# Third layer of a graph network: the sum with x leaves GpSimd and is split over two VectorE instructions

## The chip, the core and the metric

One core of one Trainium2 chip runs the whole kernel. The metric is the device time of one execution in microseconds (us). The engines are TensorE (PE, with its weight loads as PEld), VectorE (DVE), ScalarE (ACT), GpSimd (POOL) and SyncE (SP, which issues most of the transfers).

## What is computed

Sixty-four graphs of 128 nodes with 256 features go through three layers of masked attention and a two-matrix feed-forward block, each half closed by a layer norm; at the end the input x is added once more.

```python
h = jnp.maximum(_layernorm(x, axis=-1), 0.0)
x = x + _L0_gnn_ref(h, adj, attn_w, attn_b, W1, b1, W2, b2, g1, beta1, g2, beta2)
# in _L0_gnn_ref, for each of three layers:
    attn = softmax(where(mask, leaky(si + sj + attn_b[l]), -inf))
    agg = jnp.einsum('bij,bjd->bid', attn, x)
    h = layernorm(x + agg, g1[l], beta1[l])                              # LN1
    ff = gelu(h @ W1[l] + b1[l]) @ W2[l] + b2[l]
    x = layernorm(h + ff, g2[l], beta2[l])                               # LN2
```

## The kernel before

The 64 graphs are 16 groups of four graphs (512 tokens), and three layers of 16 groups make 48 steps. The features of all groups stay in `xs`. A step n runs the feed-forward block of its group in eight chunks c of 128 hidden units: TensorE makes `U` with W1 (six matmuls, L921), ScalarE turns U into `G` and its rounded copy `Ghi` with two gelu instructions (L491, L493), the remainder `Glo = G - Ghi` is made by VectorE (L661) for chunks 1 to 6 and by GpSimd (L362) for chunks 0 and 7, and TensorE adds the chunk into `F` with W2 (twelve matmuls, L946), two chunks behind W1. U and G have two buffers each, so the gelu of chunk 7 waits for the Glo of chunk 5, and W1 of chunk 2 waits for the gelu of chunk 0.

The attention of later groups and the LN2 of the group before are laid between the chunks of a step. Every engine has its own hand-written order, the same in each step; `c` below is the chunk after whose Glo the piece stands in VectorE's order:

- c = 1 to 3: `residual2` adds h to F, `statistics2` and `aggregate2` give mean and variance of the group before; then the LN1 work of the next group.
- c = 4: `reciprocal` (L633), `centre2` (four instructions, one per graph, L700: `(F - mean) * gamma` into xs, F being in PSUM), then `finish2` (four instructions, L708: `xs * rs2 + beta`, both tensors in SBUF). `rs2` comes from GpSimd.
- c = 5: `mask_scores` (L618), c = 6: `leaky_max` (L625 leaky, then L628, which makes `negm`), for the group three steps ahead.

ScalarE runs the four `exps` (L420) of that group after the two gelu instructions of chunk 7; they need negm. The gelu of chunk 0 of the next step stands behind them, with a table load on each side. GpSimd's order within a step is: Glo of chunk 0, the LN1 factors, the LN2 factors (L324, L326), the two `Hlo` of the next group (L357), in the third layer `output` (L379), then Glo of chunk 7.

`output(n, g)` waits for all of finish2 (`x_done`) and for the group's x in `xin` (`s_xin`), and adds xin to xs with one 128x1024 instruction; its semaphore `o_ready` lets SyncE load the next x into xin and store the finished group. xin is one buffer. The last group is handled behind the steps: there VectorE already adds beta to xin (L845), and the last LN2 instruction adds that sum (L869).

In the third layer the steps i = 1 to 12 are in a hardware loop; i = 0 and 13 to 15 are written out. `output` for the group before runs in steps i = 1 to 15.

Of the kernel before, what the change touches and what calls it, by code (L numbers as in the profile page):

```python
# [15 lines left out]
GPI = 4  # L16
# [8 lines left out]
def gnn_kernel(nc, x, adj, attn_w, attn_b, W1, b1, W2, b2, g1, beta1, g2, beta2, out):  # L25
# [19 lines left out]
    L, _, HID = W1.shape  # L45
    assert N == P and D % P == 0 and HID % P == 0 and B % GPI == 0
    ITEMS = B // GPI
# [7 lines left out]
    with ExitStack() as ctx:  # L55
        def sb(name, shape, dt=F32):
            return ctx.enter_context(nc.sbuf_tensor(name, shape, dt))
# [4 lines left out]
        def sem(name):  # L62
            return ctx.enter_context(nc.semaphore(name))


        xs = sb("xs", [P, ITEMS, GPI, D])
# [15 lines left out]
        xin = sb("xin", [P, GPI, D])  # L82
# [48 lines left out]
        s_xin = sem("s_xin")  # L131
# [38 lines left out]
        xb_ready = sem("xb_ready")  # L170
# [5 lines left out]
        f_free = sem("f_free")  # L176
        rs2_steps = sem("rs2_steps")
        x_done = sem("x_done")
        o_ready = sem("o_ready")

        x_g = x.rearrange("(i q) n d -> i n q d", q=GPI)
        out_g = out.rearrange("(i q) n d -> i n q d", q=GPI)
# [2 lines left out]
        G2, BE2, G1, CB, B2 = 2, 3, 4, 5, 6  # L185

        def row(l, j):

            return rows[:, l % 2, j, :]

        def row4(l, j):

            return rows[:, l % 2, j, :].unsqueeze(1).broadcast_to([P, GPI, D])
# [17 lines left out]
        def at(l, i, off):  # L211

            n = l * ITEMS + i + off
            if isinstance(n, int) and not 0 <= n < STEPS:
                return None
            return n

        def group(l, i, off):
            return (i + off) % ITEMS if isinstance(i, int) else i + off

        def layer(l, i, off):
            return (l * ITEMS + i + off) // ITEMS if isinstance(i, int) else l

        def input_group(l, i, off):

            return i + off if l == 0 and (not isinstance(i, int) or i + off < ITEMS) else None
# [24 lines left out]
        @block.sync  # L251
        def _(sp):
            def load(n):

                if not (isinstance(n, int) and n == 0):
                    sp.wait_ge(x0_done, GPI * n)
                    sp.wait_ge(mask_done, n)
                sp.dma_start(xin[:, :, :], x_g[n, :, :, :]).then_inc(s_xin, 16)
                sp.dma_start(adjin[:, :, :], adj_g[n, :, :, :]).then_inc(s_adj, 16)

            load(0)
            def load_aw(l, done):

                sp.dma_start(rows[:, l % 2, 0:2, :].rearrange("p a d -> p (a d)"),
                             attn_w[l].partition_broadcast(P)).then_inc(done, 16)

            def load_rows(l, done):

                for j, src in ((G2, g2), (BE2, beta2), (G1, g1), (CB, beta1), (B2, b2)):
                    sp.dma_start(row(l, j), src[l].partition_broadcast(P)).then_inc(done, 16)  # L270

            load_aw(0, s_const)
            sp.dma_start(ab[:, :], attn_b.partition_broadcast(P)).then_inc(s_const, 16)
            sp.dma_start(W1raw[:, :, :], W1[0].rearrange("(k p) f -> p k f", p=P)).then_inc(s_w1raw, 16)
            sp.dma_start(W2raw[:, :, :], W2[0].rearrange("(c p) d -> p c d", p=P)).then_inc(s_w2raw, 16)
            load(1)
            for dst, src in ((g1c, g1), (be1c, beta1), (b1c, b1)):
                sp.dma_start(dst[:, :, :], src.rearrange("l (k p) -> p l k", p=P),
                             allow_slow_non_contiguous=True).then_inc(s_const2, 16)
            load_rows(0, s_rows)  # L280
            load_aw(1, s_rows)
            load_rows(1, s_rows)
            with sp.Fori(2, ITEMS) as n:
                load(n)

            def load_weights(l):

                sp.wait_ge(w1_ready, KH * l)
                sp.wait_ge(w2_ready, KH * l)
                sp.dma_start(W1raw[:, :, :], W1[l].rearrange("(k p) f -> p k f", p=P)).then_inc(s_w1raw, 16)  # L290
                sp.dma_start(W2raw[:, :, :], W2[l].rearrange("(c p) d -> p c d", p=P)).then_inc(s_w2raw, 16)

            load_weights(1)
            sp.wait_ge(x_done, GPI * ITEMS)
            load_aw(2, s_rows2)
            load_rows(2, s_rows2)
            load_weights(2)

            sp.wait_ge(x0_done, GPI * ITEMS)
            sp.dma_start(xin[:, :, :], x_g[0, :, :, :]).then_inc(s_xin, 16)  # L300
            with sp.Fori(0, ITEMS - 1) as g:
                sp.wait_ge(o_ready, g + 1)
                sp.dma_start(xin[:, :, :], x_g[g + 1, :, :, :]).then_inc(s_xin, 16)
                sp.dma_start(out_g[g, :, :, :], xs[:, g, :, :]).then_inc(s_out, 16)
            for q in range(0, GPI, 2):
                sp.wait_ge(x_done, GPI * (STEPS - 1) + q + 1)
                sp.dma_start(out_g[ITEMS - 1, :, q, :], xs[:, ITEMS - 1, q, :]).then_inc(s_out, 16)
            sp.wait_ge(s_out, 16 * (ITEMS - 1 + GPI))
# [3 lines left out]
        def _(pool):  # L312
# [47 lines left out]
            def split_g(n, c):  # L360
                pool.wait_ge(gelu_done, 2 * (KH * n + c) + 2)
                nc.gpsimd.tensor_tensor(Glo[c % 4][:, :], G[:, c % 2, :], Ghi[c % 4][:, :].bitcast(F32),  # L362
                                        ALU.subtract).then_inc(glo_pool, 1)
# [8 lines left out]
            w2_lo(0, 3, KH)  # L372
            rstd(3, mv0, in_mv, ve0, rs0, in_rs)

            def output(n, g):

                pool.wait_ge(x_done, GPI * (n + 1))
                pool.wait_ge(s_xin, 16 * (ITEMS + g + 1))
                nc.gpsimd.tensor_tensor(xs[:, g, :, :], xs[:, g, :, :], xin[:, :, :], ALU.add).then_inc(o_ready, 1)  # L379

            def body(l, i, p):
                nxt, prev = at(l, i, 1), at(l, i, -1)
                split_g(at(l, i, 0), 0)
                if nxt is not None:
                    rstd1(nxt)
                if input_group(l, i, 4) is not None:
                    rstd(input_group(l, i, 4), mv0, in_mv, ve0, rs0, in_rs)
                if prev is not None:
                    rstd(prev, mv2, mv2_done, ve2, rs2, rs2_steps)
                if nxt is not None:  # L390
                    split_h(nxt, 1 - p)
                if prev is not None and layer(l, i, -1) == L - 1:
                    output(prev, group(l, i, -1))
                split_g(at(l, i, 0), KH - 1)

            steps(pool, body)
# [166 lines left out]
        def _(dve):  # L563
# [67 lines left out]
            def reciprocal(n):  # L631
                dve.wait_ge(exp_done, GPI * (n + 1))
                nc.vector.reciprocal(rden[:, :], den[:, :]).then_inc(rden_ready, 1)  # L633
# [62 lines left out]
            def centre2(n, g, p, l):  # L696

                for q in range(GPI):
                    dve.wait_ge(mv2_done, GPI * n + q + 1)
                    nc.vector.scalar_tensor_tensor(out=xs[:, g, q, :], in0=f_of(p, q), scalar=mv2[:, q, 0:1],  # L700
                                                   in1=row(l, G2), op0=ALU.subtract, op1=ALU.mult).then_inc(f_free, 1)

            def finish2(n, g, l):

                dve.wait_ge(rs2_steps, 2 * n + 2)
                for q in range(GPI):
                    dve.wait_ge(f_free, GPI * n + q + 1)
                    nc.vector.scalar_tensor_tensor(out=xs[:, g, q, :], in0=xs[:, g, q, :], scalar=rs2[:, q:q + 1],  # L708
                                                   in1=row(l, BE2), op0=ALU.mult, op1=ALU.add).then_inc(x_done, 1)

            def w1_lo(l, c0, c1):

# [52 lines left out]
            def body(l, i, p):  # L765
                n, nxt, far, last, prev = at(l, i, 0), at(l, i, 1), at(l, i, 2), at(l, i, 3), at(l, i, -1)
                new = input_group(l, i, 4)
                for c in range(KH):
# [48 lines left out]
                    if c == 4:  # L817
                        if far is not None:
                            reciprocal(far)
                        if prev is not None:  # L820
                            centre2(prev, group(l, i, -1), 1 - p, layer(l, i, -1))
                        if new is not None:
                            mask(new)
                        if prev is not None:
                            finish2(prev, group(l, i, -1), layer(l, i, -1))
# [12 lines left out]
                    if c == KH - 1:  # L838
                        if last_of_layer(l, i):
# [1 line left out]

            steps(dve, body)
            last = STEPS - 1
            dve.wait_ge(s_xin, 16 * 2 * ITEMS)
            nc.vector.tensor_tensor(xin[:, :, :], xin[:, :, :],  # L845
                                    row4(L - 1, BE2), ALU.add).then_inc(xb_ready, 1)
            lp = last % 2
            dve.wait_ge(hres_steps, 2 * STEPS)
            for b in range(BANKS):
# [7 lines left out]
                dve.wait_ge(bn2, GPI * last + (b + 1) * PER)  # L857
                for q in range(b * PER, (b + 1) * PER):
                    nc.vector.bn_aggr(mv2[:, q, :], st2[:, q, :]).then_inc(mv2_done, 1)
            dve.wait_ge(xb_ready, 1)  # L860
            for b in range(BANKS):
                for q in range(b * PER, (b + 1) * PER):
                    dve.wait_ge(mv2_done, GPI * last + q + 1)
                    nc.vector.scalar_tensor_tensor(out=xs[:, ITEMS - 1, q, :], in0=f_of(lp, q), scalar=mv2[:, q, 0:1],
                                                   in1=row(L - 1, G2), op0=ALU.subtract, op1=ALU.mult).then_inc(f_free, 1)
                dve.wait_ge(rs2_steps, 2 * last + 2 * b + 2)
                for q in range(b * PER, (b + 1) * PER):
# [3 lines left out]
                                                   op1=ALU.add).then_inc(x_done, 1)  # L871
# [140 lines left out]
```

## Time and profile before

| | us |
|---|---|
| median of three runs | 1315.05 |
| their range | 1313.45 to 1315.06 |
| the profiled execution's own time | 1314.21 |
| its span, first to last instruction | 1312.2 |
| busy time of PE, DVE, ACT, POOL | 1232.7, 1183.9, 1063.5, 603.7 |

Times in the rows are from the start of the span. An engine's busy time counts an instruction from its start to its end, waiting for a port included. A row of the timeline that says x4 is four instructions in a row, with the time from the start of the first to the end of the last. TensorE's granted clock is full over the layers shown.

### The profile page before, as it was taken

What the parts mean: (1) busy time and instruction counts of PE and PEld (TensorE: products, weight loads), DVE (VectorE), ACT (ScalarE), POOL (GpSimd) and SP (SyncE); (2) the same over time, 40 slices, a digit from 0 to 9 for tenths busy, and PEclk for the clock granted to TensorE, in tenths of its full rate; (3) what the DMA queues carried; (4) which work ended last, traced back from release to release, by engine and by line L of the source; (5) the groups of instructions that cost most, each with busy time, mean ns of one, the idle gap of its engine ahead of it and who ended that gap; (6) DMA issues with size and microseconds to landing.
All of it is one profiled execution on the core that took longest, in us unless ns stands there. A gap on an engine that the chain in (4) does not pass through costs nothing.

```text
span 1312.2 us, 26720 instructions
## 1 busy us (share of the span) xinstructions
PE 1232.7 (94%) x7880; PEld 1109.3 (85%) x7880; DVE 1183.9 (90%) x2963; ACT 1063.5 (81%) x1950; POOL 603.7 (46%) x541
## 2 busy tenths in 40 slices
PE   1499999999999999999999999999999999999997
PEld 1389899888899989999999999989888888888896
DVE  5789999999999899989989989999999999999865
ACT  3699989988988888888888888888777787787853
POOL 3335444544544443443444345344554555545562
PEclk9999999999999999999999999999999999999999
DMA  7111111111300003000000000000112111111112
GB/s 192 57 33 42 57 33 33 41 55 32 105 9 9 13 14 117 9 16 8 8 11 13 8 8 17 9 10 12 47 46 66 40 49 40 55 57 40 40 33 80
DMA packets 58474, 51.30 MB, mean 39 GB/s; under 512 B 13616, under 2 KB 51376, under 8 KB 58416
## 3 DMA queue, kind: packets, MB, share of 16 engines
q1 hardware_dynamic: 44880, 38.17, 9.4%
q10 hardware_dynamic: 13536, 12.42, 3.2%
q8 instruction: 29, 0.48, 0.2%
q14 instruction: 29, 0.24, 0.1%
HBM read 42.09 MB, written 8.48 MB: 39 GB/s over the span
## 4 chain that ended last, share of the span: by engine, by line
PE 51%; issue 20%; POOL 10%; DVE 8%; ACT 7%; DMA 1%; ACTq 1%; DVEq 0%; POOLq 0%; SPq 0%
PE F L946 23%; PE U L921 22%; PE T L896 4%; POOL xs L379 3%; POOL Glo L362 2%; PE T L905 2%; ACT G L491 2%; DVE xs L708 2%; POOL rs L335 1%; DVE xs L700 1%; ACT Ghi L493 1%; POOL Hlo L357 1%; ACT Hhi L466 1%; DMA xin<-in_x_dram 1%; PE T L889 1%
## 5 line engine op out<-in xcount | busy, mean ns | idle before, releaser
L946 PE MATMUL F<-W2hi,Ghi 128*128 128x256 f32 x1536 | 444.1, 289 | 3.7 <-DVE W2lo L721 2.9
L946 PE MATMUL F<-W2lo,Ghi 128*128 128x256 f32 x1536 | 429.4, 280 | 0.0
L946 PE MATMUL F<-W2hi,Glo 128*128 128x256 f32 x1536 | 428.8, 279 | 0.0
L491 ACT ACTIVATE G<-U,b1c 128x512 f32<-128x512 f32 x384 | 264.2, 688 | 142.7 <-PE U L921 135.3
L362 POOL TENSOR_TENSOR Glo<-G,Ghi 128x512 fp32r<-128x512 f32 x96 | 141.2, 1471 | 407.4 <-ACT Ghi L493 407.4
L946 PEld LDWEIGHTS F<-W2hi,Ghi 128*128 128x128 f32 x1536 | 290.5, 189 | 21.7 <-issue 4.9
L946 PEld LDWEIGHTS F<-W2lo,Ghi 128*128 128x128 f32 x1536 | 290.6, 189 | 12.7
L661 DVE TENSOR_TENSOR Glo<-G,Ghi 128x512 fp32r<-128x512 f32 x288 | 225.7, 784 | 75.9 <-ACT Ghi L493 75.7
L946 PEld LDWEIGHTS F<-W2hi,Glo 128*128 128x128 f32 x1536 | 289.9, 189 | 0.0
L921 PE MATMUL U<-Hhi,W1hi 128*128 128x512 f32 x768 | 245.1, 401 | 23.7 <-ACT Ghi L493 23.7
L493 ACT ACTIVATE Ghi<-U,b1c 128x512 fp32r<-128x512 f32 x384 | 263.1, 685 | 0.0
L921 PE MATMUL U<-Hlo,W1hi 128*128 128x512 f32 x768 | 240.6, 395 | 0.0
L921 PE MATMUL U<-Hhi,W1lo 128*128 128x512 f32 x768 | 239.8, 394 | 0.0
L579 DVE SCALAR_TENSOR_TENSOR junk<-xs,rows 128x256 bf16<-128x256 f32 x384 | 186.9, 541 | 18.9 <-DVE st L650 11.8
L921 PEld LDWEIGHTS U<-Hlo,W1hi 128*128 128x128 f32 x768 | 145.0, 189 | 32.2
L921 PEld LDWEIGHTS U<-Hhi,W1lo 128*128 128x128 f32 x768 | 144.6, 188 | 31.8
L324 POOL TENSOR_TENSOR ve<-mv,epsc 128x4 f32<-128x4 f32 x63 | 54.5, 866 | 223.3 <-DVE mv L694 178.4
L921 PEld LDWEIGHTS U<-Hhi,W1hi 128*128 128x128 f32 x768 | 117.0, 189 | 27.2 <-ACT Ghi L493 20.4
L420 ACT ACTIVATE e<-t,negm 128x128 f32<-128x128 f32 x192 | 98.2, 514 | 50.6 <-DVE negm L628 50.2
L357 POOL TENSOR_TENSOR Hlo<-hT,Hhi 128x512 fp32r<-128x512 f32 x96 | 136.3, 1439 | 6.1 <-ACT Hhi L466 6.0
L456 ACT ACTIVATE r<-r,nmr,rs 128x256 f32<-128x256 f32 x192 | 99.7, 593 | 18.2 <-POOL nmr L337 18.0
L326 POOL TENSOR_TENSOR rs<-ve,mhalf 128x4 f32<-128x4 f32 x63 | 109.3, 1735 | 4.9
(67 smaller groups left out, 1828.4 us busy)
## 6 DMA issues: line engine op xcount, KB each, us to landing
xin<-in_x_dram SPq DMA_DIRECT2D x32, 512.0 KB, 3.8
t<-sj_dram ACTq DMA_DIRECT2D x46, 256.0 KB, 3.1
out_dram<-xs SPq DMA_DIRECT2D x15, 512.0 KB, 4.6
adjin<-in_adj_dram SPq DMA_DIRECT2D x16, 256.0 KB, 3.9
W1raw<-in_L_gnn_W_dram SPq DMA_DIRECT2D x3, 1024.0 KB, 9.1
W2raw<-in_L_gnn_W_dram SPq DMA_DIRECT2D x3, 1024.0 KB, 11.6
rows<-in_L_gnn_attn_w_dram SPq DMA_DIRECT2D x3, 256.0 KB, 4.9
rows<-in_L_gnn_g_dram SPq DMA_DIRECT2D x6, 128.0 KB, 4.5
```

Source lines behind the costliest of these rows:

```text
L324: nc.gpsimd.tensor_tensor(ve[:, :], mv[:, :, 1], epsc[:, :], ALU.add).then_inc(steps_sem, 1)
L326: nc.gpsimd.tensor_tensor(rs[:, :], ve[:, :], mhalf[:, :], ALU.pow).then_inc(steps_sem, 1)
L357: nc.gpsimd.tensor_tensor(Hlo[p][:, k, :], hT[:, k, :], Hhi[p][:, k, :].bitcast(F32), ALU.subtract).then_inc(h_lo, 1)
L362: nc.gpsimd.tensor_tensor(Glo[c % 4][:, :], G[:, c % 2, :], Ghi[c % 4][:, :].bitcast(F32), ALU.subtract).then_inc(glo_pool, 1)
L420: nc.scalar.activation(e[:, q, :], t[:, :, q], ACT.Exp, bias=negm[:, q:q + 1], accum_out=den[:, q:q + 1]).then_inc(exp_done, 1)
L456: nc.scalar.activation(r[:, q, :], r[:, q, :], ACT.Identity, bias=nmr1[:, q:q + 1], scale=rs1[:, q:q + 1]).then_inc(n1_done, 1)
L491: nc.scalar.activation(G[:, c % 2, :], U[:, c % 2, :], ACT.Gelu, bias=b1c[:, l, c:c + 1]).then_inc(gelu_done, 1)
L493: nc.scalar.activation(Ghi[c % 4][:, :], U[:, c % 2, :], ACT.Gelu, bias=b1c[:, l, c:c + 1]).then_inc(gelu_done, 1)
L579: nc.vector.scalar_tensor_tensor(out=junk[:, k % 2, :], in0=xs[:, g, q, :], scalar=1.0, in1=row(l, a), op0=ALU.mult, op1=ALU.mult, accum_o ...
L661: nc.vector.tensor_tensor(Glo[c % 4][:, :], G[:, c % 2, :], Ghi[c % 4][:, :].bitcast(F32), ALU.subtract).then_inc(glo_ready, 1)
L921: last = nc.tensor.matmul(U[:, c % 2, :], w[:, k, cols], h[:, k, :], start=(at_ == 0), stop=(at_ == len(pairs) - 1))
L946: last = nc.tensor.matmul(F[:, p, b, d0:d0 + D], g[:, toks], w[:, c, :], start=(c == 0 and q % PER == 0 and at_ == 0), stop=(c == KH - 1 a ...
```

## The change

VectorE takes over the sum with x in the whole third layer, in the way that the last group had it already. A new function `add_beta` waits for the group's x and adds LN2's beta to it in xin; it stands at c = 4, ahead of centre2. The four instructions of finish2 take xin in place of the beta row in the third layer, so that their result is the output. `output` on GpSimd and its semaphore are removed, and SyncE waits for finish2's `x_done` in place of `o_ready`. Behind the steps the same `add_beta` serves the last group.

```diff
             with sp.Fori(0, ITEMS - 1) as g:
-                sp.wait_ge(o_ready, g + 1)
+                sp.wait_ge(x_done, GPI * ((L - 1) * ITEMS + g + 1))
                 sp.dma_start(xin[:, :, :], x_g[g + 1, :, :, :]).then_inc(s_xin, 16)
                 sp.dma_start(out_g[g, :, :, :], xs[:, g, :, :]).then_inc(s_out, 16)
...
-            def output(n, g):
-
-                pool.wait_ge(x_done, GPI * (n + 1))
-                pool.wait_ge(s_xin, 16 * (ITEMS + g + 1))
-                nc.gpsimd.tensor_tensor(xs[:, g, :, :], xs[:, g, :, :], xin[:, :, :], ALU.add).then_inc(o_ready, 1)
...
-                if prev is not None and layer(l, i, -1) == L - 1:
-                    output(prev, group(l, i, -1))
                 split_g(at(l, i, 0), KH - 1)
...
+            def add_beta(n, g):
+                dve.wait_ge(s_xin, 16 * (ITEMS + g + 1))
+                nc.vector.tensor_tensor(xin[:, :, :], xin[:, :, :], row4(L - 1, BE2), ALU.add).then_inc(xb_ready, 1)
+
             def finish2(n, g, l):
 
                 dve.wait_ge(rs2_steps, 2 * n + 2)
+                if l == L - 1:
+                    dve.wait_ge(xb_ready, g + 1)
                 for q in range(GPI):
                     dve.wait_ge(f_free, GPI * n + q + 1)
                     nc.vector.scalar_tensor_tensor(out=xs[:, g, q, :], in0=xs[:, g, q, :], scalar=rs2[:, q:q + 1],
-                                                   in1=row(l, BE2), op0=ALU.mult, op1=ALU.add).then_inc(x_done, 1)
+                                                   in1=xin[:, q, :] if l == L - 1 else row(l, BE2), op0=ALU.mult,
+                                                   op1=ALU.add).then_inc(x_done, 1)
...
                         if far is not None:
                             reciprocal(far)
+                        if prev is not None and layer(l, i, -1) == L - 1:
+                            add_beta(prev, group(l, i, -1))
                         if prev is not None:
                             centre2(prev, group(l, i, -1), 1 - p, layer(l, i, -1))
...
             last = STEPS - 1
-            dve.wait_ge(s_xin, 16 * 2 * ITEMS)
-            nc.vector.tensor_tensor(xin[:, :, :], xin[:, :, :],
-                                    row4(L - 1, BE2), ALU.add).then_inc(xb_ready, 1)
+            add_beta(last, ITEMS - 1)
...
-            dve.wait_ge(xb_ready, 1)
+            dve.wait_ge(xb_ready, ITEMS)
```

## Rows read from the trace of the kernel before

**Rows 1.** The page: the span and each engine's busy time.

```profile
span 1312.2 us, 26720 instructions
PE 1232.7 (94%) x7880; PEld 1109.3 (85%) x7880; DVE 1183.9 (90%) x2963; ACT 1063.5 (81%) x1950; POOL 603.7 (46%) x541
```

**Rows 2.** Busy time by stretch, PE PEld DVE ACT POOL: third-, second-layer step.

```profile
1007.04:1034.23 27.19, 25.64 (x166) 22.92 (x165) 25.91 (x59) 21.26 (x40) 14.35 (x12) 1.00 0.15 48
721.26:746.52 25.26, 25.26 (x166) 23.00 (x165) 22.81 (x60) 21.49 (x39) 10.97 (x10) 1.00 0.03 10
```

**Rows 3.** Line L921, 930 to 1240: PE and PEld idle for (us, times).

```profile
  ACT Ghi L493: 38.5, 24
```

**Rows 4.** Line L379, whole span: duration ns min/median/max, first and last start.

```profile
L379 POOL TENSOR_TENSOR xs<-xs,xin x15: 2784/3501/3516, 923.8 to 1295.5; 128x1024 f32 x12, 128x1024 f32<-128x1024 f32 x3
L379 POOLq FUSED_REGOPS  x12: 46/53/66, 923.6 to 1222.7; - x12
```

**Rows 5.** Timeline of DVE, one third-layer step: start, us, line, tiles.

```profile
1027.77 0.69 DVE L661 TENSOR_TENSOR Glo<-G,Ghi 128x512 fp32r<-128x512 f32 x1 [0.33 <-ACT Ghi L493]
1028.46 1.63 DVE L700 SCALAR_TENSOR_TENSOR xs<-F,mv,rows 128x256 f32 x4
1030.01 2.34 DVE L708 SCALAR_TENSOR_TENSOR xs<-xs,rs,rows 128x256 f32 x4
1032.27 0.68 DVE L661 TENSOR_TENSOR Glo<-G,Ghi 128x512 fp32r<-128x512 f32 x1
1032.87 1.09 DVE L618 SCALAR_TENSOR_TENSOR t<-masked,t 128x512 f32<-128x512 f32 x1
1033.88 2.80 DVE L661 TENSOR_TENSOR Glo<-G,Ghi 128x512 fp32r<-128x512 f32 x1
1036.61 1.78 DVE L625 SCALAR_TENSOR_TENSOR t<-t 128x512 f32<-128x512 f32 x1
1038.42 1.07 DVE L628 TENSOR_REDUCE negm<-t 128x4 f32<-128x512 f32 x1
```

**Rows 6.** Timeline of POOL, same step: first Hlo, both Hlo, output, Glo of chunk 7.

```profile
1028.13 1.48 POOL L357 TENSOR_TENSOR Hlo<-hT,Hhi 128x512 fp32r<-128x512 f32 x1
...
1028.13 2.74 POOL L357 TENSOR_TENSOR Hlo<-hT,Hhi 128x512 fp32r<-128x512 f32 x2
1032.62 3.51 POOL L379 TENSOR_TENSOR xs<-xs,xin 128x1024 f32 x1 [1.75 <-DVE xs L708]
1036.10 1.73 POOL L362 TENSOR_TENSOR Glo<-G,Ghi 128x512 fp32r<-128x512 f32 x1
```

**Rows 7.** Timeline of ACT and PE, same step: gelu of chunk 7, exps, W1 of chunk 2.

```profile
1034.23 0.69 ACT L491 ACTIVATE G<-U,b1c 128x512 f32<-128x512 f32 x1 [1.44 <-PE U L921]
...
1039.53 0.53 ACT L420 ACTIVATE e<-t,negm 128x128 f32<-128x128 f32 x1 [2.73 <-DVE negm L628]
...
1044.29 0.73 PE L921 MATMUL U<-Hhi,W1hi 128*128 128x512 f32 x2 [1.50 <-ACT Ghi L493]
```

**Rows 8.** Timeline, second layer: gelu and Glo of chunk 7, W1 of chunk 2.

```profile
721.26 0.69 ACT L491 ACTIVATE G<-U,b1c 128x512 f32<-128x512 f32 x1 [1.48 <-PE U L921]
...
722.61 1.29 POOL L362 TENSOR_TENSOR Glo<-G,Ghi 128x512 fp32r<-128x512 f32 x1 [4.95 <-ACT Ghi L493]
...
729.67 0.62 PE L921 MATMUL U<-Hhi,W1hi 128*128 128x512 f32 x2
```

**Rows 9.** The end: timeline of DVE, POOL and PE, chain of waits for the DMA.

```profile
1293.76 1.66 DVE L708 SCALAR_TENSOR_TENSOR xs<-xs,rs,rows 128x256 f32<-128x256 f32 x4
...
1302.37 1.23 DVE L845 TENSOR_TENSOR xin<-xin,rows 128x1024 f32<-128x1024 f32 x1 [3.53 <-DMA xin<-in_x_dram]
...
1299.91 1.27 POOL L362 TENSOR_TENSOR Glo<-G,Ghi 128x512 fp32r<-128x512 f32 x1 [1.62 <-ACT Ghi L493]
...
1301.99 0.28 PE L946 MATMUL F<-W2hi,Glo 128*128 128x256 f32 x1
...
1298.46 3.89 DMA xin<-in_x_dram
```

More of the change, by code:

```diff
@@ L178, in gnn_kernel @@
         x_done = sem("x_done")
-        o_ready = sem("o_ready")
         x_g = x.rearrange("(i q) n d -> i n q d", q=GPI)
```

## The prediction, made before the change was run

> **What bounds the kernel now.** I read the busy time by engine first: TensorE is busy for 94% of the span [rows 1], so an edit elsewhere pays only where TensorE stands still. The busy time by stretch shows where that is: a step of the second layer takes 25.26 us with TensorE busy throughout, a step of the third 27.19 us with TensorE busy for 25.64 [rows 2]. The waits name the gap: between 930 and 1240 us W1 waits for a gelu 24 times, 38.5 us, which counts matmul and weight load once each, so 12 places of about 1.6 us [rows 3]. Those are the twelve loop steps in which GpSimd adds x [rows 4].
>
> The timelines of one step show the mechanism. The add of x holds GpSimd from 1032.62 to 1036.13 [rows 6]. VectorE's Glo of chunk 6 starts at 1033.88, takes 2.80 us in place of 0.68, and ends at 1036.68, 0.55 after the add. Leaky starts at 1036.61 and ends at 1038.39 [rows 5], 0.56 after GpSimd's Glo of chunk 7, which ran to 1037.83 and itself took 1.73 [rows 6] against 1.29 in the second layer [rows 8]. So each engine waits for the other's whole instruction; they take turns, and the one that was already waiting goes first. centre2, which reads F from PSUM, shows no such wait: four instructions in 1.63 us beside Hlo [rows 5, 6]. From leaky the delay goes on: negm at 1038.42 [rows 5], exps at 1039.53, gelu of chunk 0 behind them, W1 of chunk 2 at 1044.29 [rows 7]. That is 10.06 us after the gelu of chunk 7 (1034.23); in the second layer it is 729.67 - 721.26 = 8.41 [rows 8]. A step loses 27.19 - 25.26 = 1.93 us: 1.65 of lateness and 0.28 that TensorE takes to get back into its rhythm.
>
> **The change, part by part.** *Removed*: 15 adds of x on GpSimd, 12 of them 3.5 us in the loop [rows 4]. GpSimd is idle around them, so only the port wait that they cause counts.
>
> *Added*: a 128x1024 add on VectorE, ahead of centre2. The same instruction behind the steps takes 1.23 us [rows 9]. I place it in the step of rows 5 to 7. It would start where centre2 starts now, 1028.46 [rows 5], beside GpSimd's first Hlo, which runs to 1028.13 + 1.48 = 1029.61 [rows 6]. A VectorE instruction of two SBUF tensors finishes its own length less 0.13 after GpSimd's end (0.68 against 0.55 above), so add_beta ends at 1029.61 + 1.10 = 1030.71, and the next starts 0.08 before that (0.68 long, 0.60 from start to start [rows 5]), at 1030.63. centre2 takes 1.55 from its start to finish2's [rows 5]: 1032.18. The second Hlo gets the port at about 1030.6, runs 1.3 and is done before that. So finish2 goes unhindered, 1.66 - 0.08 = 1.58 as at the end of the kernel [rows 9] and not 2.26 as now (1030.01 to 1032.27 [rows 5]), and Glo of chunk 5 starts at 1033.76, where it was 1032.27: 1.49 later. The new wait on xb_ready costs nothing, since add_beta ends two microseconds before it.
>
> *Who comes late next.* The gelu of chunk 7 needs Glo of chunk 5, which ends at 1034.44; it would start then, in place of 1034.23. Glo of chunk 6 stands 1.61 behind Glo of chunk 5 [rows 5]: 1035.37. Leaky follows 0.60 later: 1035.97. GpSimd asks for its Glo of chunk 7 at 1.35 after the gelu (722.61 - 721.26 [rows 8]): 1035.79, which is while Glo of chunk 6 holds the port and before leaky. By the order of turns above GpSimd goes first, from about 1035.93 for 1.28, to 1037.21; leaky ends 0.56 later, 1037.77; negm starts 0.03 and the exps 1.14 behind (1038.39, 1038.42, 1039.53 [rows 5, 7]): 1038.91. That is 0.62 us earlier than 1039.53. What is behind the exps is unchanged and still late for TensorE, so a step takes 27.19 - 0.62 = 26.57. In the twelve loop steps: 12 x 0.62 = 7.4 us. So two thirds of the loss stay, as a port wait of leaky behind Glo of chunk 7 in place of the one behind the add of x.
>
> The Trainium skill, "GPSIMD Engine Reference", section "Key points", says that GpSimd shares its SBUF interfaces with VectorE and that instructions with two SBUF inputs contend. add_beta is of that kind and centre2 is not, and the trace agrees (leaky 1.78 us, centre2 not lengthened). Without that rule add_beta would take 1.15 from start to start, leaky would come at about 1035 and ahead of GpSimd, and the sum would be that of the first rival below.
>
> *Steps 13 to 15* have no leaky and no exps, and add_beta lies beside TensorE's work: nothing.
>
> *SyncE.* x of the next group is loaded behind finish2 in place of GpSimd's add, about 2 us earlier; it takes 3.89 us [rows 9] and is wanted some 20 us later, and DMA is busy for 0.15 of the step [rows 2]. The store stands behind that load as before. Both: nothing.
>
> *The end.* In the last step add_beta costs 1.15 ahead of centre2, so finish2 (1293.76 to 1295.42 [rows 9]) ends at 1296.57. The last x was issued 0.16 after the add of x (1295.5 + 2.78 to 1298.46 [rows 4, 9]) and landed 3.89 later; now it lands at 1296.57 + 0.16 + 3.89 = 1300.62. GpSimd's last Glo holds the port to 1301.18, so the last add_beta ends at 1302.28 where it now ends at 1303.60 [rows 9]. TensorE's first bank is ready at 1301.99 + 0.28 = 1302.27 [rows 9]; VectorE can go on at 1302.3 in place of 1303.52: 1.2 us gained.
>
> *Not in the trace*: what the two new waits on register values cost VectorE in the loop. The nearest row has 46 to 66 ns for such register work on GpSimd [rows 4]. A gain is excluded, since work is only added. I take zero, since VectorE is busy around them; the upper end is 2 x 0.066 x 12 = 1.6 us.
>
> Sum: 7.4 + 1.2 = 8.6 us off the profiled 1314.21, 1305.6. The median of the runs is 0.84 higher: 1315.05 - 8.6 = 1306.4. Its own range: the first loop step starts from second-layer spacing, and if all kept that, gelu 7 would not be held back and a step would gain up to 0.9; with the register work and 0.15 of misplacement it gains 0.35. So 4.2 + 0.9 to 10.8 + 1.5: 1302.7 to 1310.
>
> **The rivals.** *Leaky gets ahead of Glo of chunk 7.* In the sum it comes 0.18 us too late (1035.97 against 1035.79), and that difference stands on three port waits. If it wins, negm comes at about 1036.7 and the exps at 1037.8, 3.6 after the gelu of chunk 7, where TensorE tolerates 5.30 - 1.65 = 3.65. The loss is gone: 12 x 1.93 + 1.2 = 24.4, 1290.7. For it: the margin is small. Against it: at 1036.61 leaky lost in just this position [rows 5, 6].
>
> *VectorE is the bound.* It is busy for 25.91 of 27.19 us [rows 2]; with 1.23 more it would be 27.14, 0.05 less: 12 x 0.05 + 1.2 = 1.8, 1313.3, no change. Against it: 25.91 holds 3.2 us of port waits in Glo and leaky [rows 5] that the sum removes in part. By the Trainium skill, "Perfetto Trace Analysis", section "Identifying the Most-Contended Engine", the engine of highest occupancy is the one to relieve; here that is VectorE, 25.91 against 22.92 for the weight loads, and the change loads it.
>
> *GpSimd keeps the port over both Hlo.* They follow each other without a gap, to 1028.13 + 2.74 = 1030.87 [rows 6]. If VectorE does not get in between, add_beta ends at 1031.97, 1.26 later than in the sum, and so does all behind it: a step is 1.26 - 0.62 = 0.64 longer than now. 12 x 0.64 - 1.2 = 6.5 slower, 1321.6. It decides from 0.62 us of extra delay on. Against it: Glo of chunk 6 did get in between the add of x and Glo of chunk 7 [rows 5, 6].
>
> **How the numbers follow.** Forecast 0.62, leaky first 0.18, VectorE the bound or another cost of that size 0.10, GpSimd keeping the port 0.10. About 0.2% (2.6 us) is what a measurement can tell from no change. Faster 0.80, same 0.10, slower 0.10. The range takes in the forecast and the first rival, with 1 us on either side: 1289.5 to 1311.
>
> **What would show it.** Right: third-layer steps of about 26.6 us; add_beta at some 2.2 us in place of 1.23; finish2 near 1.66 for four; Glo of chunk 6 at 0.68, leaky still near 1.8, ending 0.56 after GpSimd's Glo; W1 of chunk 2 still waiting for the gelu, about 1 us. Wrong: leaky at 0.68 and a step of 25.3, or add_beta over 3 us and a step over 27.2.

## The result, and the profile after

| | before | after |
|---|---|---|
| median, us | 1314.83 | 1293.06 |
| range of four runs each | 1313.45 to 1315.06 | 1292.05 to 1294.16 |
| profiled execution, its span | 1314.21, 1312.2 | 1293.92, 1291.9 |

The ratio is 0.9837, 95% interval 0.982 to 0.9854: 21.8 us faster. The forecast was 1306.4; what came is the first rival, *leaky gets ahead of Glo of chunk 7* (1290.7).

Line numbers are those of each kernel's own file (VectorE's Glo is L652 here and was L661). Busy time of the page, and of one third-layer step by stretch (PE PEld DVE ACT POOL), which answer to [rows 1] and to the first of [rows 2].:

```profile
span 1291.9 us, 26711 instructions
PE 1229.6 (95%) x7880; PEld 1108.5 (86%) x7880; DVE 1165.1 (90%) x2978; ACT 1063.7 (82%) x1950; POOL 567.4 (44%) x526
...
1002.62:1028.03 25.41, 25.41 (x166) 22.92 (x165) 24.15 (x60) 21.28 (x40) 12.06 (x10) 1.00 0.16 52
```

A third-layer step takes 25.41 us with TensorE busy throughout, where it took 27.19 with 25.64 of it busy: 1.78 us less, and over the twelve loop steps about 21 us less. VectorE got an instruction more and is busy for 1.76 us less, since most of its port waits went.

The waits of the third layer (925 to 1220 us: who waited for whom, us, times, longest) no longer hold W1 (L919) behind the gelu of chunk 0, 12 times in [rows 3]. What stands there is the gelu of chunk 7 behind VectorE's Glo of chunk 5:

```profile
ACT G L482 <- DVE Glo L652: 20.2, 12, 1.7
ACT G L482 <- PE U L919: 13.2, 23, 0.8
```

The timeline of one step after the change, VectorE, then GpSimd (both Hlo; Glo of chunk 7), then the gelu of chunk 7 and the exps; it answers to [rows 5 to 7]:

```profile
1021.31 0.69 DVE L652 TENSOR_TENSOR Glo<-G,Ghi 128x512 fp32r<-128x512 f32 x1 [0.33 <-ACT Ghi L484]
...
1022.00 2.23 DVE L696 TENSOR_TENSOR xin<-xin,rows 128x1024 f32<-128x1024 f32 x1
1024.16 1.65 DVE L691 SCALAR_TENSOR_TENSOR xs<-F,mv,rows 128x256 f32 x4
1025.73 1.66 DVE L705 SCALAR_TENSOR_TENSOR xs<-xs,rs,xin 128x256 f32 x4
1027.31 0.68 DVE L652 TENSOR_TENSOR Glo<-G,Ghi 128x512 fp32r<-128x512 f32 x1
1027.91 1.05 DVE L609 SCALAR_TENSOR_TENSOR t<-masked,t 128x512 f32<-128x512 f32 x1
1028.89 0.67 DVE L652 TENSOR_TENSOR Glo<-G,Ghi 128x512 fp32r<-128x512 f32 x1
1029.49 0.67 DVE L616 SCALAR_TENSOR_TENSOR t<-t 128x512 f32<-128x512 f32 x1
...
1021.68 3.71 POOL L356 TENSOR_TENSOR Hlo<-hT,Hhi 128x512 fp32r<-128x512 f32 x2
1029.37 1.95 POOL L361 TENSOR_TENSOR Glo<-G,Ghi 128x512 fp32r<-128x512 f32 x1 [3.98 <-ACT Ghi L484]
...
1028.03 0.69 ACT L482 ACTIVATE G<-U,b1c 128x512 f32<-128x512 f32 x1 [1.72 <-DVE Glo L652]
1031.30 0.52 ACT L411 ACTIVATE e<-t,negm 128x128 f32<-128x128 f32 x1 [0.70 <-DVE negm L619]
```

add_beta waits for the first Hlo (2.23 us in place of 1.23) and finish2 is unhindered (1.66 for four). GpSimd starts its Glo of chunk 7 at 1029.37, leaky starts at 1029.49, 0.12 later: the order of the forecast. But leaky takes 0.67 us and GpSimd's Glo 1.95: it was GpSimd that stood back.

### The profile page after: what moved, and what is told of

Same layout as the page of the kernel before. It is cut to its first block, busy times and chain, and to the rows that moved or that the text cites. A ratio compares the mean times of both kernels' runs of the same rounds, so it can differ in the third digit from the quotient of the medians.

```text
span 1291.9 us, 26711 instructions
## 1 busy us (share of the span) xinstructions
PE 1229.6 (95%) x7880; PEld 1108.5 (86%) x7880; DVE 1165.1 (90%) x2978; ACT 1063.7 (82%) x1950; POOL 567.4 (44%) x526
## 4 chain that ended last, share of the span: by engine, by line
PE 71%; issue 12%; DVE 7%; POOL 6%; ACT 3%; DMA 1%; POOLq 0%; ACTq 0%; DVEq 0%
PE F L944 32%; PE U L919 31%; PE T L894 5%; PE T L903 3%; POOL Hlo L356 2%; PE T L887 1%; POOL rs L325 1%; POOL ve L323 1%; DVE junk L570 1%; DMA xin<-in_x_dram 1%; POOL Glo L361 1%; POOL rs L334 1%; DVE Glo L652 1%; DVE xs L705 1%; DVE t L616 1%
## 5 line engine op out<-in xcount | busy, mean ns | idle before, releaser
L652 DVE TENSOR_TENSOR Glo<-G,Ghi 128x512 fp32r<-128x512 f32 x288 | 198.8, 691 | 76.7 <-ACT Ghi L484 76.5
L919 PE MATMUL U<-Hhi,W1hi 128*128 128x512 f32 x768 | 245.2, 401 | 6.7 <-ACT Ghi L484 6.7
L919 PE MATMUL U<-Hlo,W1hi 128*128 128x512 f32 x768 | 240.1, 394 | 0.0
L919 PE MATMUL U<-Hhi,W1lo 128*128 128x512 f32 x768 | 239.5, 393 | 0.0
L919 PEld LDWEIGHTS U<-Hlo,W1hi 128*128 128x128 f32 x768 | 144.7, 188 | 32.2
L919 PEld LDWEIGHTS U<-Hhi,W1lo 128*128 128x128 f32 x768 | 144.7, 188 | 31.8
L356 POOL TENSOR_TENSOR Hlo<-hT,Hhi 128x512 fp32r<-128x512 f32 x96 | 149.1, 1572 | 7.0 <-ACT Hhi L457 6.9
L919 PEld LDWEIGHTS U<-Hhi,W1hi 128*128 128x128 f32 x768 | 117.5, 190 | 8.0 <-issue 7.6
```

Source lines behind the costliest of these rows:

```text
L356: nc.gpsimd.tensor_tensor(Hlo[p][:, k, :], hT[:, k, :], Hhi[p][:, k, :].bitcast(F32), ALU.subtract).then_inc(h_lo, 1)
L652: nc.vector.tensor_tensor(Glo[c % 4][:, :], G[:, c % 2, :], Ghi[c % 4][:, :].bitcast(F32), ALU.subtract).then_inc(glo_ready, 1)
L919: last = nc.tensor.matmul(U[:, c % 2, :], w[:, k, cols], h[:, k, :], start=(at_ == 0), stop=(at_ == len(pairs) - 1))
```

## The experiments

All edits are to the changed kernel, except in the last. "Step" is a step of the loop i = 1 to 12 of the third layer. "The port" stands for what VectorE and GpSimd share: in [rows 5, 6] each waits for the other's whole instruction. Leaky is called held where it takes about 1.8 us in place of 0.68. Each run's time stands beside runs of the kernel before on the same chip, whose medians were 1313.8 to 1314.1. A time that has no ratio beside it is that of one execution, and steps are counted in the one execution that was profiled.

**Is it the port, or GpSimd being late with Glo of chunk 7?** Two kernels put work back in GpSimd's old place:

```diff
+                if prev is not None and layer(l, i, -1) == L - 1:
+                    pool.wait_ge(x_done, GPI * (prev + 1))
+                    for s_ in range(3):                                     # e5_pool_pow
+                        nc.gpsimd.tensor_tensor(spare[:, s_, :], epsc[:, :], mhalf[:, :], ALU.pow)
...
+                    nc.gpsimd.tensor_tensor(spare[:, :, :], xs[:, group(l, i, -1), :, :],   # e6_pool_add
+                                            xs[:, group(l, i, -1), :, :], ALU.add)
                 split_g(at(l, i, 0), KH - 1)
```

Expected of the first and of the second:

> The changed kernel with three pow instructions on 128x4 constants on GpSimd (about 1.0 us each, hardly any data) where its add of x stood: behind the wait for finish2, ahead of its Glo of chunk 7, in steps i = 1 to 15 of the third layer. GpSimd is held for some 3.2 us as before, without holding the port. If the loss of the kernel before came from the port (Glo and leaky stalled): steps stay at about 25.4 us, time 1293 to 1295. If it came from GpSimd being late with its Glo of chunk 7: steps back to about 27.2, time about 1314.

> The same with one 128x1024 add of xs to itself into a spare tile on GpSimd in that place (its result is not used, nothing waits for it but GpSimd's own next instruction). If the port is the cause: Glo of chunk 6 takes 2.8 us or more, leaky 1.8 us, and as finish2 ends 1.2 us later against TensorE than in the kernel before, the step is about 28.4 us, time about 1329. If GpSimd's lateness is the cause: as with the pow instructions.

Measured: 1293.03 us with the pow instructions, 1326.22 with the add. GpSimd's timeline of one step of the first, GpSimd's and VectorE's of one step of the second:

```profile
1026.71 4.54 POOL L389 TENSOR_TENSOR spare<-epsc,mhalf 128x4 f32<-128x4 f32 x3 [2.08 <-DVE xs L710]
1031.21 1.30 POOL L362 TENSOR_TENSOR Glo<-G,Ghi 128x512 fp32r<-128x512 f32 x1
```

```profile
1037.55 3.09 POOL L388 TENSOR_TENSOR spare<-xs 128x1024 f32 x1 [2.19 <-DVE xs L709]
1040.61 1.74 POOL L362 TENSOR_TENSOR Glo<-G,Ghi 128x512 fp32r<-128x512 f32 x1
...
1038.86 2.34 DVE L656 TENSOR_TENSOR Glo<-G,Ghi 128x512 fp32r<-128x512 f32 x1
1041.12 1.78 DVE L620 SCALAR_TENSOR_TENSOR t<-t 128x512 f32<-128x512 f32 x1
```

Occupied for 4.54 us with hardly any data, longer than by the add of x, GpSimd costs nothing, though its Glo of chunk 7 starts 2.6 us later against the gelu: VectorE's Glo of chunk 6 and leaky take 0.67 to 0.70 us in all twelve steps. The add of the same size as the old one brings both stalls of VectorE back (2.34 and 1.78 us). So the loss of the kernel before came from the port and not from GpSimd's time. The mean step of the second kernel was 28.2 us, close to the 28.4 expected, but not every step was alike: leaky was held in 8 of 12, with steps up to 30.3 us, and in the other four the add itself stood back (4.4 us in place of 3.1) and the step took 25.5. That mixture was not expected; the next three runs take it up.

**Why did leaky win?** Short port-free instructions move leaky against GpSimd's Glo, ahead of VectorE's Glo of chunk 6 (so that leaky stays directly behind it) or between the two:

```diff
+                    if c == 6 and l == L - 1 and last is not None:
+                        for s_ in range(K):          # K = 1, 2, 4: e8_late1, e1_late2, e2_late4
+                            nc.vector.reciprocal(spare[:, s_, :], mhalf[:, :])
                     if c not in POOL_CHUNKS:
                         split_g(n, c)
...
+                        if l == L - 1 and last is not None:          # e3_gap1 alone
+                            nc.vector.reciprocal(spare[:, 0, :], mhalf[:, :])
                         if last is not None:
                             leaky_max(last)
```

Expected of e1_late2, e2_late4 and e3_gap1:

> The changed kernel with two short port-free VectorE instructions (reciprocals of a constant, 0.09 us apart each) between mask_scores and the Glo of chunk 6 in the third layer, so that this Glo and leaky stand 0.18 us later and leaky starts about 0.29 us after GpSimd's Glo of chunk 7 in place of 0.11, still directly behind VectorE's Glo. Theory A (a VectorE instruction directly behind another keeps the port, however long GpSimd has been waiting): leaky stays at 0.68 us, the step at 25.4 to 25.6 us, the time at 1293 to 1296. Theory B (GpSimd gets the port once it has waited long enough, somewhere between the 0.13 and 0.51 us seen): if 0.29 is long enough leaky takes 1.8 us, the step about 26.6, the time about 1307; if not, as A.

> The same with four such instructions: leaky starts about 0.47 us after GpSimd's Glo of chunk 7, directly behind VectorE's Glo, which itself starts 0.13 us before GpSimd's. Theory A: leaky 0.68 us, step 25.6 to 25.8, time 1295 to 1298. Theory B: leaky about 1.8 us, step about 26.8, time about 1309.

> The changed kernel with one such port-free instruction between VectorE's Glo of chunk 6 and leaky, so that leaky starts about 0.20 us after GpSimd's Glo and the port is free for some 0.09 us ahead of it. Theory A: GpSimd gets the port, leaky takes about 1.7 us, step 26.4 us, time about 1305. Theory B: only the waiting counts, 0.20 us, less than in the first run of this call; if leaky keeps 0.68 there, it keeps it here, time 1293 to 1294.

The fourth, e8_late1, was chosen after these three had been seen:

> The changed kernel with one port-free instruction between mask_scores and VectorE's Glo of chunk 6: leaky starts about 0.20 us after GpSimd's Glo of chunk 7, as in e3, but directly behind VectorE's Glo. In e3 leaky lost in 12 of 12 steps with 0.20 and a free port ahead of it; directly behind it lost in none of 12 with 0.11, in 5 of 12 with 0.23 and in 6 of 12 with 0.36. Theory C (where two VectorE instructions follow directly and GpSimd is waiting, either may win; with a moment between them GpSimd always does): leaky loses in none or some of the 12 steps, not in all; each lost step costs 1.1 us; time 1293 to 1301. Theory D (only the time since GpSimd's start counts, 0.20 us being enough): 12 of 12 lost, time about 1306.

| | leaky starts after GpSimd's Glo, us | leaky held, of 12 steps | time, us |
|---|---|---|---|
| the change | 0.11 | 0 | 1293.06 |
| e8_late1 | 0.17 | 4 | 1298.91 |
| e1_late2 | 0.23 | 5 | 1300.8 |
| e2_late4 | 0.36 | 6 | 1302.83 |
| before | 0.51 | 12 | 1314.83 |
| e3_gap1 (port free ahead of leaky) | 0.19 | 12 | 1305.95 |

Leaky's line in the twelve steps, duration ns min/median/max and first and last start, of the change, e8_late1 and e3_gap1, one fence each:

```profile
L616 DVE SCALAR_TENSOR_TENSOR t<-t x12: 671/684/710, 927.8 to 1207.2; 128x512 f32<-128x512 f32 x12
```

```profile
L617 DVE SCALAR_TENSOR_TENSOR t<-t x12: 675/695/1782, 928.1 to 1211.5; 128x512 f32<-128x512 f32 x12
```

```profile
L617 DVE SCALAR_TENSOR_TENSOR t<-t x12: 1685/1692/1716, 926.9 to 1218.3; 128x512 f32<-128x512 f32 x12
```

Two steps of e1_late2, busy time by stretch and the timeline of leaky and of GpSimd's Glo; the first lost, the second won, with 0.24 and 0.22 us between the starts:

```profile
977.37:1003.97 26.60, 25.65 (x166) 22.96 (x165) 25.35 (x62) 21.26 (x39) 11.57 (x10) 1.00 0.16 49
1030.59:1056.10 25.51, 25.51 (x166) 22.89 (x165) 24.26 (x62) 21.29 (x39) 12.17 (x10) 1.00 0.16 51
...
978.95 1.77 DVE L617 SCALAR_TENSOR_TENSOR t<-t 128x512 f32<-128x512 f32 x1
...
1032.15 0.69 DVE L617 SCALAR_TENSOR_TENSOR t<-t 128x512 f32<-128x512 f32 x1
...
978.71 1.46 POOL L362 TENSOR_TENSOR Glo<-G,Ghi 128x512 fp32r<-128x512 f32 x1 [3.98 <-ACT Ghi L485]
...
1031.93 2.08 POOL L362 TENSOR_TENSOR Glo<-G,Ghi 128x512 fp32r<-128x512 f32 x1 [3.98 <-ACT Ghi L485]
```

One step of e3_gap1, VectorE's Glo of chunk 6, the short instruction and leaky, then GpSimd's Glo:

```profile
1032.15 0.68 DVE L653 TENSOR_TENSOR Glo<-G,Ghi 128x512 fp32r<-128x512 f32 x1
1032.75 0.17 DVE L836 RECIPROCAL spare<-mhalf 128x4 f32<-128x4 f32 x1
1032.84 1.70 DVE L617 SCALAR_TENSOR_TENSOR t<-t 128x512 f32<-128x512 f32 x1
...
1032.64 1.34 POOL L362 TENSOR_TENSOR Glo<-G,Ghi 128x512 fp32r<-128x512 f32 x1 [3.98 <-ACT Ghi L485]
```

Theories A and B fall, both in their plain form: directly behind VectorE's own Glo leaky neither always wins (A) nor loses from a fixed wait on (B), and e1_late2 and e2_late4 took times that neither had given. C holds against D: with about the same distance, 0.19 and 0.17 us, leaky lost 12 of 12 with a free port ahead of it and 4 of 12 without. The change itself is the closest comparison: there too GpSimd's Glo starts 0.48 us behind VectorE's (1029.37 and 1028.89 above; here 1032.64 and 1032.15, 0.49), and without the short instruction leaky won 12 of 12. A lost step costs 26.60 - 25.51 = 1.09 us. What decides a step between 0.15 and 0.37 us was not found: in e1_late2 both outcomes stand at the same distances, and 4, 5 and 6 of 12 are too close together to show that a longer wait of GpSimd loses more. Why all twelve were lost before, where VectorE's Glo had itself been held, was not separated either.

**What does add_beta cost?** e4_no_beta takes the call of add_beta out of c = 4; finish2 waits for the load of x instead.

> The changed kernel without add_beta in the steps (LN2's beta is left out of the third layer for all groups but the last; finish2 still adds x). It measures what the added VectorE instruction costs. If it costs only what is seen in steps 33 to 47 (0.14 us in each of twelve loop steps and 1 us of waiting in step i = 14): 2.7 us faster than the change, about 1290.3. If VectorE with 24.2 us of work in a 25.4 us step is the bound: faster by up to 12 x 1.2 = 14 us, about 1279.

Measured 1290.48 us (ratio to before 0.9823, 0.9794 to 0.9851), steps of 25.26 us:

```profile
1001.41:1026.67 25.26, 25.26 (x166) 22.99 (x165) 22.84 (x60) 21.38 (x39) 10.91 (x10) 1.00 0.16 51
```

So add_beta costs about 2.6 us in all, and VectorE isn't the bound. The intervals of the two ratios overlap, but the traces agree: from the third layer's first W1 matmul to the last W2 matmul it is 408.05 us with add_beta and 405.48 without.

**Two better placements.** e7_beta_c1 moves add_beta to c = 1, away from Hlo. e9_add_behind leaves the kernel before as it was and lets GpSimd do its Glo of chunk 7 first:

```diff
                     if c == 1:
                         if new is not None:
                             statistics0(new)
+                        if prev is not None and layer(l, i, -1) == L - 1:    # e7_beta_c1, taken from c == 4
+                            add_beta(prev, group(l, i, -1))
                         if prev is not None:
                             residual2(prev, 1 - p)
...
+                adds = prev is not None and layer(l, i, -1) == L - 1         # e9_add_behind
+                behind = adds and not (isinstance(i, int) and i == ITEMS - 1)
-                if prev is not None and layer(l, i, -1) == L - 1:
+                if adds and not behind:
                     output(prev, group(l, i, -1))
                 split_g(at(l, i, 0), KH - 1)
+                if behind:
+                    output(prev, group(l, i, -1))
```

Expected of e7_beta_c1 and e9_add_behind:

> The changed kernel with add_beta moved from c = 4 to c = 1, ahead of residual2, where VectorE still has idle time in front of the Glo of chunks 3 and 4 (0.41 and 0.33 us in the changed kernel) and where GpSimd holds no long instruction. Expected: add_beta 1.2 us in place of 2.2, Glo of chunk 5 about 0.5 us later than in the second layer in place of 1.5, gelu of chunk 7 no longer held back, no wait of TensorE in step i = 14: steps 25.26 us, 2.7 us faster than the change, about 1290.3. The rival: mean and variance come later, GpSimd's rs2 and Hlo with them, and finish2 is stalled behind Hlo: no faster than the change, 1293.

> The kernel before, with GpSimd's add of x put behind its Glo of chunk 7 in place of ahead of it, in all steps but the last (i = 15). Nothing is moved to VectorE. GpSimd then holds the port from about 2.6 to 5.5 us after the gelu of chunk 7, when VectorE runs negm, residual (T in PSUM) and statistics1, which have no two tensors in SBUF; only the first of the dots could be held, until about 5.5. If the port in front of leaky was the whole loss of the kernel before: steps of 25.3 to 25.5 us and a time of 1291 to 1294, as the change. If moving the add to VectorE was what paid: steps near 27, time 1310 to 1315.

Measured: 1290.84 us (ratio to before 0.9821, 0.9808 to 0.9835) and 1290.94 (0.9823, 0.9806 to 0.9841). Of e7_beta_c1, add_beta's line and a step by stretch; of e9_add_behind, a step by stretch and GpSimd's timeline:

```profile
L696 DVE TENSOR_TENSOR xin<-xin,rows x16: 1209/1213/1226, 910.9 to 1276.8; 128x1024 f32<-128x1024 f32 x16
...
1026.73:1051.99 25.26, 25.26 (x166) 23.00 (x165) 23.83 (x60) 21.41 (x39) 10.99 (x10) 1.00 0.16 53
```

```profile
1000.98:1026.24 25.26, 25.26 (x166) 22.99 (x165) 22.81 (x60) 21.38 (x39) 13.24 (x11) 1.00 0.18 52
...
1002.33 1.30 POOL L362 TENSOR_TENSOR Glo<-G,Ghi 128x512 fp32r<-128x512 f32 x1 [4.95 <-ACT Ghi L497]
1003.58 2.40 POOL L379 TENSOR_TENSOR xs<-xs,xin 128x1024 f32 x1
```

Both reach the second layer's 25.26 us [rows 2]. In e7_beta_c1 no add_beta waits for a port; in e9_add_behind GpSimd's add takes 2.40 us in place of 3.51 [rows 6], without VectorE in its way. Two instructions of GpSimd in the other order give the whole gain and need nothing on VectorE. Both medians are about 2 us under that of the change, but the intervals overlap; it is the profiles that tell them apart.

## Why the prediction was wrong

**Right: what bounds the kernel.** The third layer lost time to the port and not to GpSimd's work (e5_pool_pow, e6_pool_add, e9_add_behind), through the chain leaky, negm, exps, gelu, W1. The range, 1289.5 to 1311, holds 1293.06 only because it had been drawn to take in the first rival.

**Right: the shift on VectorE.** Glo of chunk 5 stands 6.00 us behind Glo of chunk 4 (1021.31 to 1027.31), before 4.50 [rows 5]: 1.50 later, forecast 1.49. add_beta takes 2.23, forecast 2.25. The gelu of chunk 7 is held by that Glo, as forecast. Leaky starts 0.12 behind GpSimd's Glo, forecast 0.18. The rivals in which VectorE is the bound, or GpSimd keeps the port over both Hlo, are out: a step without add_beta is only 0.15 us shorter (e4_no_beta), and add_beta got in between.

**Failed: "By the order of turns above GpSimd goes first."** In the changed kernel leaky went first in 12 of 12 steps, 0.10 to 0.12 us behind the start of GpSimd's Glo. The order of turns was read from one place, [rows 5, 6], where GpSimd had been waiting for 0.5 us and VectorE's Glo had itself been held. The trace of before held nearly the case of the forecast: in the first layer seven steps have leaky directly behind VectorE's Glo and just behind the start of GpSimd's. Leaky's line there (205 to 372 us), and VectorE's and GpSimd's timeline of one of them:

```profile
L625 DVE SCALAR_TENSOR_TENSOR t<-t x7: 672/675/694, 213.1 to 366.5; 128x512 f32<-128x512 f32 x7
...
213.11 0.68 DVE L625 SCALAR_TENSOR_TENSOR t<-t 128x512 f32<-128x512 f32 x1
...
213.00 1.95 POOL L362 TENSOR_TENSOR Glo<-G,Ghi 128x512 fp32r<-128x512 f32 x1 [4.11 <-ACT Ghi L493]
```

0.11 us apart, leaky 0.68 and GpSimd 1.95: the same picture as after the change, and seven times of seven. In the first layer of all eleven traces of this case there are 78 such meetings, 0.01 to 0.13 us apart, and leaky won every one. Read, these rows would have spoken for the first rival, though not for the forecast's own distance: at 0.15 to 0.18 us (e8_late1) leaky lost 4 of 12. That leaky won all twelve steps hung on 0.12 us in place of 0.18, so the rival came in full partly by luck. The Trainium skill, "GPSIMD Engine Reference", section "Key points", says that the two engines contend for the SBUF interfaces; the trace agrees, but the outcome hung on who goes first, and that is told only by these rows and by the runs.

The price of the lost race was right: e3_gap1, in which leaky loses every step, has steps of 26.49 us (forecast 26.57) and takes 1305.95 us (forecast 1306.4), 7.9 less than the runs beside it (forecast 8.6). That the time comes so near is partly luck: shorter steps, 12 x 0.08 = 1.0 us, make up for the 1 us that the forecast missed in step i = 14, below. Busy time of one of its steps:

```profile
1031.30:1057.79 26.49, 25.72 (x166) 23.03 (x165) 25.24 (x61) 21.30 (x40) 11.44 (x10) 1.00 0.15 50
```

**Failed: "Steps 13 to 15 ... nothing."** Step i = 14 lost about 1 us: 24.08 us from its first W1 matmul to that of the next step, 22.99 in e4_no_beta. There TensorE has no aggregation of a later group between W1 of chunk 7 and W2 of chunk 5, so the late Glo of chunk 5 is on the path. PE's timeline there:

```profile
1255.14 0.63 PE L919 MATMUL U<-Hlo,W1hi 128*128 128x512 f32 x2
1256.58 0.36 PE L944 MATMUL F<-W2hi,Ghi 128*128 128x256 f32 x1 [0.82 <-DVE Glo L652]
```

With the 0.15 us that each loop step still takes over 25.26 (12 x 0.15 = 1.8), this makes about the 2.6 us that add_beta costs, and is why the rival's 1290.7 was missed by 2.4.

**Right: the end.** The last group's chain starts 1.1 us earlier against the last gelu, forecast 1.2: VectorE goes on at 1283.13, 3.82 after the gelu at 1279.31, before 4.95. GpSimd's last Glo held the port ahead of the last add_beta, as forecast, which took 1.76 (timeline and chain of waits):

```profile
1281.25 1.76 DVE L696 TENSOR_TENSOR xin<-xin,rows 128x1024 f32<-128x1024 f32 x1 [2.75 <-DMA xin<-in_x_dram]
1283.13 0.70 DVE L849 TENSOR_TENSOR F<-F,hres 128x512 f32<-128x512 f32 x1
...
1279.31 0.69 ACT G L482
```

## What to carry to other kernels

Where two engines share a port, look for when the long holder runs against the instructions that the critical engine waits for: here the order of two GpSimd instructions was worth 23 us of 1314. When a forecast hangs on a race of 0.1 or 0.2 us, search the whole trace for every place where the same two instructions meet at about that distance, in other layers too, before a rule is made from one of them. And for each step that is written out at the end of a loop, ask what filled the gap there in the loop.

## What the runs showed of the hardware

Between a GpSimd instruction that waits for the port and a second VectorE instruction directly behind the first, VectorE won every meeting up to 0.13 us behind GpSimd's start (78 in the first layers, 12 in the changed kernel). From 0.15 us on the winner isn't fixed: at about 0.17, 0.23 and 0.36 us VectorE lost 4, 5 and 6 steps of 12. One short reciprocal of 128x4 between the two, which put the second 0.09 us later, let GpSimd win 12 of 12 at 0.19. The other way round, VectorE won too: add_beta, waiting for the port, got in between GpSimd's two Hlo in 12 of 12 steps of the changed kernel (2.22 to 2.24 us). So a kernel whose steps hang on such a meeting can have steps of two lengths, 25.51 and 26.60 us in e1_late2, mixed within one execution.
